# One product over all four heads where a loop made four, in the attention values, the merge and the gates

## The diff under test

In `values`, `merge` and `gating` the loop over the four heads is gone; each product is one instruction whose operands have a level for the head, with the per-head factor repeated over the four values of the head.

```diff
             def values(g):
 
                 dve.wait_ge(s["weights_back"], g + 1)
-                for h in range(HEADS):
-                    at = slice(2 * HEADS + h * EXPERTS, 2 * HEADS + (h + 1) * EXPERTS)
-                    last = V.tensor_tensor(rows[:, g, :, :, at], rows[:, g, :, :, at],
-                                           rows[:, g, :, :, HEADS + h].unsqueeze(3).to_broadcast([P, CHUNKS, PART_OWNERS, EXPERTS]), ALU.mult)
-                last.then_inc(s["vals_made"], 1)
+                all_rows = rows[:, g, :, :, :].rearrange("p c o v -> p (c o) v")
+                by_head_k = all_rows[:, :, 2 * HEADS:ROW].rearrange("p n (h k) -> p n h k", h=HEADS)
+                V.tensor_tensor(by_head_k, by_head_k, all_rows[:, :, HEADS:2 * HEADS].unsqueeze(3).to_broadcast([P, CHUNKS * PART_OWNERS, HEADS, EXPERTS]),
+                                ALU.mult).then_inc(s["vals_made"], 1)
...
-                for h in range(HEADS):
-                    at = slice(h * EXPERTS, (h + 1) * EXPERTS)
-                    V.tensor_tensor(acc_n[:, :, at], acc_n[:, :, at], old_m[:, :, h].unsqueeze(2).to_broadcast([P, PART_TILES, EXPERTS]), ALU.mult)
-                    last = V.tensor_tensor(gf[:, :, at], fe[:, :, h].unsqueeze(2).to_broadcast([P, PART_TILES, EXPERTS]),
-                                           far_h[:, at].unsqueeze(1).to_broadcast([P, PART_TILES, EXPERTS]), ALU.mult)
-                slink(last)
+                NHK = [P, PART_TILES, HEADS, EXPERTS]
+                acc_hk = acc_n.rearrange("p t (h k) -> p t h k", h=HEADS)
+                V.tensor_tensor(acc_hk, acc_hk, old_m.unsqueeze(3).to_broadcast(NHK), ALU.mult)
+                slink(V.tensor_tensor(gf[:, :, :].rearrange("p t (h k) -> p t h k", h=HEADS), fe.unsqueeze(3).to_broadcast(NHK),
+                                      far_h.rearrange("p (h k) -> p h k", h=HEADS).unsqueeze(1).to_broadcast(NHK), ALU.mult))
...
-                for t in range(HEADS):
-                    last = V.tensor_tensor(gf[:, :, t * EXPERTS:(t + 1) * EXPERTS], agg_g[:, :, 2 * HEADS + t * EXPERTS:2 * HEADS + (t + 1) * EXPERTS],
-                                           over(agg_g[:, :, HEADS + t], [P, PART_TILES, EXPERTS], 2), ALU.mult)
-                glink(last)
+                glink(V.tensor_tensor(heads(gf[:, :, :]), heads(agg_g[:, :, 2 * HEADS:ROW]),
+                                      den.unsqueeze(3).to_broadcast([P, PART_TILES, HEADS, EXPERTS]), ALU.mult))
```

## The program it belongs to

```python
h = (x_flat @ W_gat).reshape(M, HEADS, NUM_EXPERTS)
e = leaky_relu(a_src[src] + a_dst[dst], negative_slope=0.2)
e_max = segment_max(e, dst, num_segments=M)
ee = exp(e - e_max[dst])
denom = segment_sum(ee, dst, num_segments=M)
alpha = ee / (denom[dst] + 1e-16)
msg = h[src] * alpha[:, :, None]
agg = segment_sum(msg, dst, num_segments=M).reshape(M, HEADS * NUM_EXPERTS) + b_gat
scores = _layernorm(agg, ln_gamma, ln_beta).reshape(M, HEADS, NUM_EXPERTS).mean(1)
topk_s, topk_i = top_k(scores, TOP_K)
w = softmax(topk_s, axis=-1)
for ei in range(NUM_EXPERTS):
    g = where(topk_i == ei, w, 0.0).sum(-1)
    hh = gelu(x @ W1[ei] + b1[ei])
    out = out + g[..., None] * (hh @ W2[ei] + b2[ei])
```

## Where the time went without the edit

| what | value |
|---|---|
| median of 3 runs | 1077.13 us |
| the profiled execution's own time | 1078.19 us |
| its span | 1076.4 us |
| DVE (VectorE) busy | 850.9 us (79%), 2684 instructions |
| PE (TensorE) busy | 760.4 us (71%) |
| POOL (GpSimd) busy | 642.0 us (60%), 595 instructions |
| ACT (ScalarE) busy | 454.3 us (42%) |
| the gathers, L592 | x384, 446.9 us busy, mean 1164 ns |
| first and last start of the gathers | 449.4 and 1012.1 us |
| part 3 in the chain that ended last: the merge's eight products | 1046.86 to 1048.04 us |
| part 3 in that chain: the gates' four products | 0.64 us from 1050.26 us |
| part 3 in that chain: first ScalarE scaling by the gates (L1089) | 1061.99 us |
| the gathers beside the value products of parts 0 and 1 | 0.99 to 1.00 us each |

### Its profile

One profiled execution on the slowest core, in us unless ns is written; L12 is line 12 of the kernel. 1 busy time (PEld: TensorE's weight loads), 2 busy tenths in 40 slices (PEclk: granted clock), 3 DMA queues, 4 the chain that ended last, 5 costly groups with the idle time before them and its releaser, 6 DMA issues. The chain is left out here.

```text
span 1076.4 us, 15875 instructions
## 1 busy us (share of the span) xinstructions
PE 760.4 (71%) x4636; PEld 631.3 (59%) x4636; DVE 850.9 (79%) x2684; ACT 454.3 (42%) x1146; POOL 642.0 (60%) x595
## 2 busy tenths in 40 slices
PE   0103788899999969969999999999995303443423
PEld 0102667678888858758888888888883202131123
DVE  7998678858888869997999920788887598989388
ACT  1007877866666546435555555000001303425223
POOL 2003334447777760277777777888888787777500
PEclk9999889989999969989999999655555555566656
DMA  8000111112222112122222220000000202334401
GB/s 250 6 15 25 30 33 48 48 42 59 62 59 62 19 10 44 61 49 72 85 69 68 87 48 9 7 7 6 7 7 9 48 8 59 106 114 137 124 10 40
DMA packets 72794, 55.14 MB, mean 51 GB/s; under 512 B 32534, under 2 KB 65433, under 8 KB 72732
## 3 DMA queue, kind: packets, MB, share of 16 engines
q1 hardware_dynamic: 56204, 48.72, 14.5%
q0 software_dynamic: 16384, 5.54, 6.1%
q10 hardware_dynamic: 144, 0.20, 0.0%
HBM read 36.65 MB, written 17.76 MB: 51 GB/s over the span
## 5 line engine op out<-in xcount | busy, mean ns | idle before, releaser
L592 POOL DMA_INDIRECT sb_arena<-table,sb_arena x384 | 446.9, 1164 | 164.0 <-issue 116.7
L576 POOL DMA_INDIRECT sb_late<-lists,sb_window_at x128 | 128.7, 1006 | 50.3 <-issue 42.0
L773 PE MATMUL ps_four<-sb_late 128*128 128x64 bf16 x1064 | 137.5, 301 | 3.7 <-DVE sb_late L1435 0.3
L1433 DVE TENSOR_TENSOR sb_late<-sb_far_lo,sb_iota_lo 128x1792 bf16<-128x1792 bf16 x76 | 83.0, 1092 | 69.1 <-PE ps_four L773 66.4
L773 PEld LDWEIGHTS ps_four<-sb_late 128*128 128x128 bf16 x1064 | 122.4, 143 | 18.5 <-DVE sb_late L1435 15.6
L746 PE MATMUL ps_four<-sb_we,sb_arena 128*128 128x128 f32 x1024 | 131.3, 281 | 0.0
L746 PEld LDWEIGHTS ps_four<-sb_we,sb_arena 128*128 128x128 f32 x1024 | 119.1, 191 | 14.5 <-issue 14.5
L738 PE MATMUL ps_H<-sb_x2nT,sb_we 128*128 (+1 forms) x512 | 125.5, 390 | 0.7 <-DVE sb_be_parts L1226 0.7
L980 ACT ACTIVATE sb_arena<-ps_H,sb_be_c 128x256 f32<-128x256 f32 x256 | 106.7, 471 | 32.4 <-PE ps_H L738 30.7
L554 POOL TENSOR_TENSOR sb_root<-sb_var,sb_nhalf 128x6 f32<-128x6 f32 x15 | 20.2, 1345 | 154.3 <-DVE sb_var L1297 85.6
L738 PEld LDWEIGHTS ps_H<-sb_x2nT,sb_we 128*128 128x128 f32 x512 | 95.9, 197 | 12.0 <-DVE sb_be_parts L1226 0.8
(11 more groups left out here) (283 smaller groups left out, 1434.2 us busy)
## 6 DMA issues: line engine op xcount, KB each, us to landing
outputs<-sb_arena SPq DMA_DIRECT2D x24, 512.0 KB
sb_arena<-outputs SPq DMA_DIRECT2D x12, 1024.0 KB, 6.3
sb_arena<-in_adj SPq DMA_DIRECT2D x32, 256.0 KB, 2.9
sb_arena<-table,sb_arena POOLq DMA_INDIRECT x384, 2.9
sb_x2nT<-in_L_ffn_edge_index SPq DMA_DIRECT2D x8, 512.0 KB, 7.6
sb_xs<-in_x SPq DMA_DIRECT2D x32, 128.0 KB
out_x<-sb_xs SPq DMA_DIRECT2D x12, 256.0 KB, 2.6
sb_late<-lists,sb_window_at POOLq DMA_INDIRECT x128
```

The lines of the kernel that those rows point to most:

```text
L576: pool.indirect_dma_start(bk.bitcast(i32)[:, p * WINDOW:(p + 1) * WINDOW], None, lists, bass.IndirectOffsetOnAxis(ap=window_at[:, p:p + 1] ...
L592: pool.indirect_dma_start(rows[:, g, c, o, :], None, table[0:M, :], bass.IndirectOffsetOnAxis(ap=idxT[:, at:at + 1], axis=0), bounds_check ...
L773: last = nc.tensor.matmul(ps_F, hot_lo[k][:, :, c], hot_hi[k][:, :, c], start=(first and c == 0), stop=(end and c == FB - 1))
L1433: V.tensor_tensor(hot_lo[k], far_lo[:, bass.ds(b * FB, FB)].unsqueeze(1).to_broadcast([P, P, FB]), iota_lo[:, :, :], ALU.is_equal)
```

## Expected

The last stretch waits for GpSimd's 384 gathers, then VectorE's part 3. Savings of 0.2 us (values), 0.4 (merge) and 0.2 (gates) sum to 0.8 us off 1077.13, giving 1076.4 us, between 1075.2 and 1078.2.

## Timing with the edit

The kernel needs nearly the same time, 0.23% less.

Over 22 runs of each kernel the changed one took 1075.90 us (median, 1073.18 to 1079.15) and the one before 1078.14 us (1075.66 to 1080.81): a ratio of 0.9977, with a 95% interval of 0.9969 to 0.9986, or 1.5 to 3.3 us less. A few executions fell into a slower state (over 1150 us); the ratios leave them out, and are not the quotients of the medians printed beside them.

What follows compares the result with a forecast made beforehand.

Steps and rivals of the forecast that it cites:

- The products of part 3: Values, merge and gates after the last gather: 0.2, 0.4 and 0.2 us less, 0.8 us in all, 0.08% of the span.
- The extra level in the pattern: Value product of 1,536 elements: a three-level pattern slower than 1.04 ns an element would cost less than the 3 us gather delay.
- Parts 0 to 2 are hidden: VectorE's work in parts 0 to 2 runs behind GpSimd's gathers, so its saving counts for nothing; only part 3 counts.
- what they save there is not worth anything: VectorE time saved in parts 0 to 2, while gathers still run, was given no worth.
- The feared delay of the gathers: Long value products in parts 0 to 2 each delay one gather 1 us: 3 us, 1079.3 us; not likely in full.
- slope and operand types: Value products of 1,536 elements: same slope and operand types as the short ones, so the full 3 us delay is unlikely.

## Looking back

### Why the prediction was right, and which step missed

**What made the kernel faster.** The part that is shown: the products that stand behind the last gather, in the last of the four parts (part 3), became shorter by 0.83 us together. The kernel fell by 2.2 us in the first comparison and by 1.0 us in the second; what lies beyond 0.83 us is in part the last gather landing earlier (0.8 us in one pair of traces), and for the rest without a shown cause.

**The products of part 3.** The prediction took 0.8 us off the line of work that follows the last gather: 0.2 for the values, 0.4 for the merge, 0.2 for the gates. This is right, and it is the one part of the outcome that is fully shown. Measured were 0.2, 0.41 and 0.20 us. From the first work on part 3's rows (L1053) to the end, the kernel before and a kernel with merged products in parts 0 to 2 alone took 60.86 and 60.91 us, and the five kernels with merged products and nothing added in part 3 took 60.03 to 60.14 us. The product of 1,536 elements took 1758 ns, predicted 1750; 256 took 424 ns, as predicted. The extra level in the pattern did not slow it.

**Parts 0 to 2 are hidden.** The prediction counted them as worth nothing, because GpSimd's 384 gathers run back to back and set when part 3 can start. In the main it held. Twelve further products of 0.46 us, 5.5 us in all, spread over parts 0 to 2 of the changed kernel, gave 1077.44 us, beside 1077.73 for the kernel before (ratio 1.0007, 0.9990 to 1.0023). The same twelve in part 3 gave 1081.72 us, and lengthened the stretch from L1053 to the end by 5.5 us. So the place matters: 4.3 of the 5.5 us come only from standing in part 3. But it is not shown that parts 0 to 2 are worth nothing. The changed kernel without the extra products, compared with the kernel before on its own, had ratios of 0.9977 and 0.9991, which puts the price of twelve products in parts 0 to 2 somewhere between 1 and 3 us, and not clear of the noise by the second of these ratios.

**The step that missed: "what they save there is not worth anything".** VectorE's time in parts 0 to 2 also sets when the expert outputs are loaded and the finished nodes stored. If these transfers still run when the last gather is issued, it lands later. From the last gather's start to L1053 it was 3.49 us before, and 2.70 to 2.77 us in the five traces whose parts 0 to 2 had the merged products and nothing added to them. In those five the store of 256 KB of finished nodes that VectorE's last product releases had been issued 2.45 to 5.05 us ahead of the last gather, in the kernel before only 1.14 us ahead. With 5.5 us more of VectorE's time in those parts it was 4.32 us, with a store 1.83 us ahead. With loops in parts 0 to 2 and only part 3 merged it was 2.92 us, the store coming 0.64 us behind the gather's start, so the loss depends on how the transfers happen to fall; the two traces of the changed kernel itself have the store 2.45 and 5.04 us ahead. The term is 0.8 us in the pair of traces of before and after, and the prediction had none for it. That the transfers cause it rests on the DMA engines' share at that moment (full in the case of 4.32 us, 0.35 in the case of 2.70) and on the store's place in all eight traces. No run moved the transfers alone.

**The feared delay of the gathers.** The prediction's strongest way to a slower kernel was that a value product of 1,536 elements would hold up one gather per part by 1 us, 3 us in all. It did hold one up per part, by 0.73, 0.73 and 0.38 us, in parts 0 to 2. The prediction's reason for thinking it unlikely, that slope and operand types are those of the short products, did not hold: the four short products in a row left their gather at 1.00 us and the one long product did not. What the prediction did not see is that the delay moved the following gather out of the next long operation, a subtraction, which had cost it 0.97 us each time. At these places 2.90 us of delay became 1.84. Elsewhere the shift made new ones: in part 1 one gather beside the products that add expert outputs took 2.57 us, where its counterpart before took 1.26. Over the whole stretch from 838 us on, the sum of what gathers took beyond their 1.00 us was 16.1 and 16.8 us in the two traces with loops in parts 0 to 2 and 16.0 to 18.8 us in the six with merged products: no gain, and no loss that one trace each can tell.

**The size of the outcome.** Forecast were 1076.4 us, 0.8 us under the kernel before, in a range of 1075.2 to 1078.2, and with 91% a change within 0.2%. Measured were 1075.90 us against 1078.14, a ratio of 0.9977 (0.9969 to 0.9986), so the time lies in the range, but the fall of 2.2 us is larger than 0.8 and at 0.23% just past the bound, where the prediction had put 4%. That the time comes within 0.5 us of the forecast is partly luck: the forecast started from 1077.13 us, the median of 3 runs, which lies 1.0 us under that of 22 runs, and this offsets most of the 1.4 us by which the fall was larger than forecast. A second set of 12 runs of the same changed kernel gave 0.9991 (0.9976 to 1.0006), which is a fall of 1.0 us by the ratio, with an interval that holds both numbers. The stretch from L1053 to the end explains 0.8 us, and the earlier landing of the last gather up to 0.8 more. The rest of the 2.2 us has no shown cause. In the first pair of traces the first gather already starts 1.3 us earlier (448.1 against 449.4 us), behind code that the change doesn't touch. The eight traces spread by 3.6 us in the start of one copy (L919, 228.1 to 231.7 us) that runs before any gather, and the changed kernel's own two traces differ by 2.3 us in the start of the last gather. With 48 more instructions in a branch that is not taken, which makes the program longer and changes none of its work, the changed kernel took 1077.16 us, beside 1076.74 without them; program length is thus not shown to be a cause, though 12 runs could hide 1 us. Whether the mean fall is nearer 1 or 2 us stays open.

### What to carry to other kernels

Merging short operations on an engine saves each one's fixed share: here 0.07 us for each of the 12 instructions removed from the line that follows the last gather (0.83 us in all), and little where another engine sets the pace; how little, these runs do not settle. Find the stretch that is exposed, measure it as a difference between two events inside one trace (here from the first work on the last part's rows to the end, steady to 0.1 us over five kernels), and don't expect the whole kernel's time, which wanders by microseconds, to show a gain of 0.1%. Hidden work isn't quite free either: look at which transfers it triggers and what lands late beside them.

### What was not expected of the hardware

- A gather issued by GpSimd inside a long VectorE operation on two operands in SBUF, the on-chip memory, ended 0.87 us after that operation's end: 843.90 us behind a product that ended at 843.03, and 847.44 us behind the first of two subtractions of 1,152 elements, which started at 845.21 and takes 1.36 us. Beside four products of 384 elements in a row, started at the same 0.90 us into them, it took its usual 1.00 us.
- Short operations do not always spare the gathers. In the kernel before, a gather that started at 960.88 us, within a run of 16 products of 128 elements that lasted from 958.84 to 963.12 us, took 3.10 us and ended 0.86 us after the run; in another such run, from 902.70 us, gathers at 903.99 and 905.29 us took 1.00 us each. What tells the two cases apart is not shown.
- One delayed gather shifts the phase of all that follow, so a new collision can remove an old one (at three places 1.84 us of delay in place of 2.90) or add one (2.57 us in place of 1.26 for one gather).
- The landing of one 128-row gather went from 2.7 us after its start to 4.3 us in the one trace where the DMA engines were full at that moment.
- ScalarE's first counting operation (L893) started at 86.4 to 86.5 us in all eight traces, and L919 behind that loop at 228.1 to 231.7 us, in code that is the same in all of them.
